# Expert stage: GpSimd issues its gathers and scatters in pairs, behind a signal of TensorE

**Profiler page.** How to read it: one execution, slowest core, us unless ns; L and a number is a source line. 1 busy time by engine, 2 the same in 40 slices (tenths; PEclk the granted TensorE clock), 3 DMA queues, 4 the chain that set the end, 5 groups by cost and what they waited for, 6 DMA issues and landing times.

```text
span 974.2 us, 22538 instructions
## 1 busy us (share of the span) xinstructions
PE 795.1 (82%) x7657; PEld 593.1 (61%) x7658; DVE 584.3 (60%) x1478; ACT 481.4 (49%) x1150; POOL 551.8 (57%) x719
## 2 busy tenths in 40 slices
PE   5899999999999999972448787877877868868776
PEld 3556666666666666541147777767867868767722
DVE  4678888888888888818934344434434334334445
ACT  1377777777777777756623232222222222322337
POOL 6246666666666666653055656665656656566543
PEclk9999999999999999985769889889898888899978
DMA  5334444444444444204911111111111111112178
GB/s 171 105 123 137 137 137 136 133 136 134 135 130 133 134 134 129 76 8 178 176 37 36 44 43 41 45 44 40 44 41 42 44 42 41 41 45 41 39 239 285
DMA packets 71596, 93.98 MB, mean 96 GB/s; under 512 B 10336, under 2 KB 50016, under 8 KB 71232
## 3 DMA queue, kind: packets, MB, share of 16 engines
q1 hardware_dynamic: 62640, 74.21, 24.3%
q0 software_dynamic: 8704, 17.98, 7.1%
q10 hardware_dynamic: 144, 0.35, 0.1%
HBM read 56.26 MB, written 34.14 MB: 93 GB/s over the span
## 4 chain that ended last, share of the span: by engine, by line
PE 22%; another core or an unknown queue 12%; issue 7%; DVE 4%; ACT 3%; DMA 2%; POOL 0%; POOLq 0%; ACTq 0%; DVEq 0%; SPq 0%
PE ps_xy L1232 7%; PE ps_a L1214 5%; PE ps_b L1214 4%; PE ps_h L1246 3%; PE ps_xy L1237 2%; DVE h L1169 1%; DMA pick<-picked_rows 1%; ACT act_a L1123 1%; ACT rows_out L1127 1%; DVE z_stats L1185 1%; ACT x_high L1131 1%; DVE h_t L1175 0%; DVE x_low L1161 0%; ACT normal L1145 0%
## 5 line engine op out<-in xcount | busy, mean ns | idle before, releaser
L378 DVE TENSOR_REDUCE neg_max<-ps_s 128x6 f32<-128x768 f32 x256 | 240.9, 951 | 41.7 <-PE ps_s L565 33.7
L242 POOL TENSOR_SCALAR_AFFINE_SELECT probs<-probs 128x512 f32<-128x512 f32 x256 | 162.4, 634 | 158.4 <-ACT probs L313 157.7
L313 ACT ACTIVATE probs<-ps_st 128x768 f32<-128x768 f32 x256 | 207.5, 811 | 67.5 <-PE ps_st L579 65.9
L1123 ACT ACTIVATE act_a<-ps_a 128x352 f32<-128x352 f32 x136 | 63.5, 467 | 307.2 <-DMA dense<-shift_t 183.9
L1104 POOL DMA_INDIRECT picked_rows<-rows_out,pairs x136 | 134.1, 986 | 130.4 <-ACT rows_out L1127 104.5
L1097 POOL DMA_INDIRECT xg<-x_rows,pairs x136 | 131.6, 968 | 79.8 <-issue 40.5
L1161 DVE TENSOR_TENSOR x_low<-ps_xy,x_high 128x128 fp32r<-128x128 f32 x136 | 39.1, 287 | 201.5 <-ACT x_high L1131 128.9
L559 PE MATMUL ps_s<-dense 32*128 32x256 f32 (+1 forms) x1024 | 118.1, 307 | 16.1 <-ACT probs L313 9.8
L1232 PE MATMUL ps_xy<-w_sb,h_t 128*128 (+1 forms) x816 | 127.1, 297 | 1.7 <-ACT rows_out L1127 1.7
L559 PEld LDWEIGHTS ps_s<-dense 32*128 32x128 f32 x1024 | 81.5, 192 | 76.3 <-issue 61.1
L1232 PEld LDWEIGHTS ps_xy<-w_sb,h_t 128*128 128x128 f32 (+1 forms) x816 | 118.2, 209 | 6.7 <-issue 6.3
(11 more groups left out here) (181 smaller groups left out, 1392.8 us busy)
## 6 DMA issues: line engine op xcount, KB each, us to landing
dense_rows<-split SPq DMA_DIRECT2D x32, 512.0 KB, 2.7
dense<-dense_rows SPq DMA_DIRECT2D x64, 256.0 KB
dense<-dense_rows SPq DMA_DIRECT2D x64, 128.0 KB
pick<-picked_rows SPq DMA_DIRECT2D x16, 512.0 KB, 6.0
x_rows<-y_all SPq DMA_DIRECT2D x8, 520.0 KB, 7.1
xt_sb<-xt SPq DMA_DIRECT2D x32, 128.0 KB, 2.3
x_sb<-x SPq DMA_DIRECT2D x32, 128.0 KB, 2.4
out<-normal SPq DMA_DIRECT2D x16, 256.0 KB
```

Source lines behind the costliest of these rows:

```text
L242: last = pool.affine_select(out=part, in_=part, compare_op=ALU.is_ge, fill=0.0, base=0, pattern=[[0, 2 * BLOCKS], [1, P]], channel_multipl ...
L313: act.activation(probs[:, g, 2 * half:2 * half + 2, 0:L + P], ps_st[:, :, 0:L + P], ACT.Exp, scale=float(HEAD_DIM) ** -0.5).then_inc(exp_d ...
L378: v.tensor_reduce(out=neg_max[:, h * GROUP + j:h * GROUP + j + 2, :], in_=ps_s[:, j:j + 2, 0:L + P].rearrange("p b (c t) -> p b c t", t=P) ...
```

**Old kernel.**

| | before |
|---|---|
| time, median of 3 (lowest to highest) | 975.5 us (974.15 to 981.39) |
| the profiled execution: time, span | 975.9 us, 974.2 us |
| mean granted clock of TensorE | 0.915 |
| busy in the span: TensorE, VectorE, ScalarE, GpSimd | 795.1, 584.3, 481.4, 551.8 us |
| gathers: count, mean | 136, 968 ns |
| scatters: count, mean | 136, 986 ns |

**Computes.**

```python
x = _layernorm(x + attention(x))            # x: 32 x 256 x 128, 16 heads, causal
logits = xt @ Wg.T                          # 8 experts
w, idx = jax.lax.top_k(softmax(logits), 2)  # each token goes to 2 experts
w = w / (w.sum(axis=-1, keepdims=True) + 1e-20)
h = silu(einsum('td,ehd->teh', xt, W1)) * einsum('td,ehd->teh', xt, W3)   # hidden 352
out = einsum('teh,edh->ted', h, W2)
y = einsum('te,ted->td', cw, out)           # cw: the weights w at the chosen experts
x = _layernorm(x + y)
```

**Patch.** GpSimd's loop goes by two tiles: two gathers, then the two scatters that belong to them. Ahead of the gathers of tiles s and s+1 it waits for TensorE's front_done of step s-6, the one in which the result of tile s-11 is made. The waits inside a gather and a scatter stay, and so do the buffers and the lead of 12 tiles.

```diff
-            for s in range(n + LEAD):
+            def gather(s):
+                wait(pool, share_ready, s - ROWS_IN)
+                pool.indirect_dma_start(
+                    out=xg[:, s % ROWS_IN, :], out_offset=None, in_=x1_rows,
+                    in_offset=bass.IndirectOffsetOnAxis(ap=pairs[:, s, 0:1], axis=0),
+                ).then_inc(gathered[s % ROWS_IN], 16)
+
+            def scatter(i):
+                wait(pool, y_taken, i)
+                pool.indirect_dma_start(
+                    out=out_rows, out_offset=bass.IndirectOffsetOnAxis(ap=pairs[:, i, 1:2], axis=0),
+                    in_=rows_out[:, i % ROWS_OUT, :], in_offset=None,
+                ).then_inc(scattered[i % ROWS_OUT], 16)
+
+            for s in range(0, n + LEAD, 2):
                 if s < n:
-                    wait(pool, share_ready, s - ROWS_IN)
-                    pool.indirect_dma_start(
-                        out=xg[:, s % ROWS_IN, :], out_offset=None, in_=x1_rows,
-                        in_offset=bass.IndirectOffsetOnAxis(ap=pairs[:, s, 0:1], axis=0),
-                    ).then_inc(gathered[s % ROWS_IN], 16)
-                i = s - LEAD
-                if i >= 0:
-                    wait(pool, y_taken, i)
-                    pool.indirect_dma_start(
-                        out=out_rows, out_offset=bass.IndirectOffsetOnAxis(ap=pairs[:, i, 1:2], axis=0),
-                        in_=rows_out[:, i % ROWS_OUT, :], in_offset=None,
-                    ).then_inc(scattered[i % ROWS_OUT], 16)
+                    front(pool, s + 1 - LEAD + BEHIND)
+                    gather(s)
+                    gather(s + 1)
+                if s >= LEAD:
+                    scatter(s - LEAD)
+                    scatter(s + 1 - LEAD)
```

**Effect.** The kernel now needs 2.3% less time.

The kernel takes 955.67 us (median of 10 runs, 953.99 to 959.27) against 977.79 us before (10 runs beside it): a ratio of 0.9774, 95% interval 0.9752 to 0.9796, so 2.3% faster. The profiled execution took 957.65 us with a span of 955.9 us, 18.3 us less than the profiled execution before; the mean granted clock is 0.943 against 0.915.

What follows compares the result with a forecast made beforehand. The prediction took GpSimd's own 2.58 us a tile as the floor, with 0.6 us idle above it. A fifth of that idle time, 0.12 us a tile or 16 us over 136 tiles, was to go: 960 us, range 915 to 995.

Steps and rivals of the forecast that it cites:

- GpSimd as the limit: Expert stage: GpSimd's own 2.58 us a tile is the floor, and it idles about 0.6 us a tile.
- Starting on TensorE's signal in place of ScalarE's result: GpSimd's loop: two gathers start on TensorE's signal, in place of standing before a scatter until ScalarE has written.
- The order as part of the gain: GpSimd's loop: two gathers take 2.58 us, by then both results should be there and the scatters go without a wait.
- A fifth of the idle time, 0.12 us a tile: Expert stage: of 0.6 us idle a tile, some 80 us over 136 tiles, a fifth is gained, 16 us.
- One of the doubts: Expert stage: gathers now start two steps later relative to their use, a reason for counting on only a fifth.
- What TensorE waits for: Expert stage: TensorE waits about 0.6 us a tile, mostly ahead of the first product, for ScalarE.
- What holds ScalarE: Expert stage: ScalarE stands up to 6.4 us, cause not shown; transfers were taken to be part of the ring of waits.
- The feared way: Expert stage: a pair's first scatter starts late, a result buffer frees late, ScalarE and TensorE stop; 27 us more, 1003 us.

**Why the prediction was right.**

The prediction was 960 us (915 to 995), faster by some 16 us; the kernel takes 955.67 us, 22 us less than before. The cause is the added wait: GpSimd leaves its pause on front_done, TensorE's signal of the first half of a step, and no longer on ScalarE's result. With the old order and the wait alone the kernel took 953.97 us (ratio 0.9809 to the 973.09 us of before, measured beside it), with the new order and no wait 974.06 us (ratio 1.0005).

- **GpSimd as the limit: right.** It was taken to need 2.58 us a tile and to idle 0.6 us more. The gain of the profiled execution can be counted in its idle time. In the expert stage the pauses over 0.5 us between transfers were 54 with 105.2 us in all, and are 70 with 91.6 us; their median went from 2.13 to 1.23 us. There are more of them because GpSimd now mostly issues four transfers in a row, where before it mostly issued six. That is 13.6 us, and 16 of the 0.30 us gaps inside such series of issues are gone, 4.8 us. Together 18.4 us, and the time from the first to the last transfer fell by 17.8 us (437.2 to 419.4).
- **Starting on TensorE's signal in place of ScalarE's result: right.** The signal reaches GpSimd and ScalarE together. Before, ScalarE's two operations (0.36 us to the start of the second, 0.36 us for it) and the reaction of GpSimd stood between the signal and the scatter, which at 710.57 us started 1.00 us after ScalarE's first operation of the step:

```profile
709.57 0.46 ACT L1123 ACTIVATE act_a<-ps_a 128x352 f32<-128x352 f32 x1 [5.61 <-PE ps_xy L1237]
709.93 0.36 ACT L1127 ACTIVATE rows_out<-ps_xy,slot_share 128x128 f32<-128x128 f32 x1
```

  Now GpSimd's gather starts 0.24 us after ScalarE's first operation (705.02 and 704.78 us), and by the time the scatters' turn comes the results are there.
- **The order as part of the gain: wrong.** The prediction had the two gathers cover ScalarE's work, so that the scatters go without a wait. The scatters do go without one, but they do so in the old order too, where their wait for ScalarE's result fell from 31.9 to 0.6 us in 140 us once the wait was added.
- **A fifth of the idle time, 0.12 us a tile: right in size, and partly by luck.** From ScalarE's step 10 to step 126 a tile went from 3.19 to 3.06 us, 15.3 us in all. But the fifth was a discount for doubts and not worked out from how long the new pause would be. One of the doubts, that gathers now start later relative to their use, cost nothing: TensorE waited 11.3 us for gathers, 11.4 us before. The prediction did not count the start: before, GpSimd issued 13 gathers back to back there, now it waits from the fifth on, and the first ten steps are 4.8 us shorter. The last steps gave 2.2 us back.
- **What TensorE waits for: read too firmly.** The prediction put its waits ahead of the first product mostly down to ScalarE; the profile gave 23.6 us to ScalarE and 21.4 us to nothing that it shows. Nothing in the sum hung on it.
- **What holds ScalarE: left open by the prediction, now narrowed.** It is front_done, which mostly comes late while GpSimd issues transfers back to back: in the changed kernel the one for a transpose shown until 701.13 us came at 704.76, 0.96 us after GpSimd's last issue of the series had ended. At the start of the stage this is seen without scatters: before, where GpSimd issued 13 gathers in a row, a transpose ran from 501.78 to 502.05 us and ScalarE's step for it began at 507.52, after the last gather's issue had ended at 506.05; after, with gathers two by two, ScalarE's steps follow each other by 1.5 to 2.1 us. But issues in a row are not the whole condition: among the same 13 gathers the five signals from 493.25 to 500.39 us came within 0.02 us of their transposes' ends. The granted clock rises after them (0.50 from 496 to 500 us, 1.00 from 504 to 508 us); no run shows what it is that sets in there.

Before, a transpose of TensorE and ScalarE's first operations in the series of 13 gathers (timeline; the name dense<-shift_t stands for front_done, whose semaphore a transfer of the attention stage had used):

```profile
500.41 0.46 ACT L1123 ACTIVATE act_a<-ps_a 128x352 f32<-128x352 f32 x1 [1.34 <-PE ps_xy L1237]
...
501.78 0.27 PE L1237 MATMUL ps_xy<-cst,xg 128*128 128x128 f32 x1
...
507.52 0.46 ACT L1123 ACTIVATE act_a<-ps_a 128x352 f32<-128x352 f32 x1 [6.48 <-DMA dense<-shift_t]
```

After, ScalarE in the same steps:

```profile
500.19 0.46 ACT L1131 ACTIVATE act_a<-ps_a 128x352 f32<-128x352 f32 x1 [1.34 <-PE ps_xy L1245]
...
502.17 0.47 ACT L1131 ACTIVATE act_a<-ps_a 128x352 f32<-128x352 f32 x1 [1.34 <-PE ps_xy L1245]
...
503.70 0.47 ACT L1131 ACTIVATE act_a<-ps_a 128x352 f32<-128x352 f32 x1 [0.90 <-PE ps_xy L1245]
```

- **Why no more than a fifth came.** The wait shortens a pause but doesn't take away what makes it: in most series of four issues the signal still comes only about 1.0 us after the last one. With two indirect transfers in a row and GpSimd kept busy otherwise (the rows stored by SyncE in tile order, an addition of 1.07 us in place of each scatter) a tile took 2.47 us and the kernel 882.77 us; with nothing in place of the scatters a tile took 2.2 us and the kernel 847.07 us. Both leave out the placing of the rows, and each ran once.
- **The feared way did not come about.** A late scatter that keeps a result buffer from ScalarE does not show in the changed kernel. It does show with four gathers and four scatters to a round: ScalarE waited 53.7 us of 140 us for the buffers, and the kernel took 988.04 us.
- **The clock is no cause that was shown.** The granted clock rose from 0.89 to 0.98 between 560 and 700 us, but with the wait alone it was 0.95 there at no longer time.

What stays open is the mechanism in the chip by which a series of such transfers delays TensorE's signals, what else it takes besides the series, and whether the number of issues or of transfers in flight counts.

**What to carry to other kernels.**

Where an engine that issues transfers back to back waits now and then for another engine, look at what ends its pause. If a pause can't be avoided, put it where the earliest signal of the chain ends it, and not where the last link of the same chain does, and place behind it work that doesn't need that last link. When a wait's releaser has an impossible name, look for a reused semaphore, and lay the consumer's start beside the end of the producer's row. A change of two parts is to be taken apart before its story is told: here the order alone gave nothing (974.06 against 973.09 us) and the added wait alone gave the gain (953.97 us). The wait ahead of every single gather, in the old order, took 944.96 us in the one execution that there is, so the pairs are not needed and may cost a little.

**What the runs showed of the hardware.**

- While GpSimd issued four indirect transfers in a row, a signal of TensorE came 3.6 us after the shown end of the matmul that carries it, in one bunch with the next (0.18 us apart for two steps of 2.08 us), 0.96 us after the last issue's end; in the series of 13 gathers one came 5.5 us late, and the five before it were prompt. Over the stage of the changed kernel ScalarE's step began over 3 us after its transpose's shown end in 50 of 133 steps. With two issues in a row and GpSimd busy with an addition for the rest, it began over 0.5 us after that end in 2 of 133.
- A signal of VectorE was not held in the same stretch of the changed kernel: the copy of the hidden rows from 701.64 to 702.19 us was told of at 702.20, while GpSimd issued scatters.
- In the full pipeline an issue of such a transfer takes GpSimd 0.96 to 1.00 us and the next starts 0.30 us later. The landing of the scatter at 702.82 is recorded from 704.91 us, 1.1 us after its row ends. The Trainium skill, "Perfetto Trace Analysis", section "DMA Instruction — SWDGE (GPSIMD)", says that such a row ends when the descriptors are written, not when the data has moved; the trace agrees by these 1.1 us.
